# Queries and keys projected head-dim-first, rotated by a shuffle, scored in three row-group products

**Profile.** How to read it: one execution, slowest core, us unless ns; L and a number is a source line. 1 busy time by engine, 2 the same in 40 slices (tenths; PEclk the granted TensorE clock), 3 DMA queues, 4 the chain that set the end, 5 groups by cost and what they waited for, 6 DMA issues and landing times.

```text
span 1542.8 us, 25957 instructions
## 1 busy us (share of the span) xinstructions
PE 1431.6 (93%) x8680; PEld 979.2 (63%) x8680; DVE 1010.6 (66%) x2722; ACT 490.2 (32%) x905; POOL 516.3 (33%) x1000
## 2 busy tenths in 40 slices
PE   5999999698999999999999998999999999999995
PEld 4777777574557655765666566656765576667553
DVE  6777777663875686568656855685668466847682
ACT  2222122112351443135313531353135214431532
POOL 0454444542340343035212521252125213421421
PEclk9989999889999999999999999999999999999997
DMA  6232323244674357335733663366337534752532
GB/s 210 90 109 82 123 82 123 71 127 154 208 249 120 93 191 250 70 96 191 247 70 96 205 233 69 96 211 227 73 102 234 195 74 137 235 169 63 161 113 34
DMA packets 140093, 219.28 MB, mean 142 GB/s; under 512 B 18641, under 2 KB 86225, under 8 KB 139937
## 3 DMA queue, kind: packets, MB, share of 16 engines
q1 hardware_dynamic: 123824, 191.88, 35.8%
q0 software_dynamic: 16144, 25.74, 9.1%
HBM read 183.90 MB, written 33.98 MB: 141 GB/s over the span
## 4 chain that ended last, share of the span: by engine, by line
PE 54%; issue 18%; DVE 3%; ACT 2%; DMA 1%; POOL 1%; DVEq 0%; SPq 0%; POOLq 0%; ACTq 0%
PE ring L1157 8%; PE ea L1134 6%; PE ring L57 6%; PE ring L1237 5%; PE eb L1134 5%; PE ring L1172 5%; PE ring L1186 5%; PE sum_bank L1202 5%; PE o_bank L1202 5%; PE eb L1222 4%; DVE stack_q L1104 2%; ACT stack_q L972 1%; ACT prob L945 1%; DMA wgu<-in_w_up 1%; PE ea L1142 1%
## 5 line engine op out<-in xcount | busy, mean ns | idle before, releaser
L810 POOL TENSOR_TENSOR pool_idle<-pool_zero 128x1 f32<-128x1 f32 x296 | 68.8, 232 | 814.1 <-PE ea L1124 352.8
L1035 DVE CUSTOM_DVE_ANT_0 ring<-ring,mask 128x512 f32<-128x512 f32 (+3 forms) x512 | 234.4, 519 | 55.1 <-issue 55.1
L945 ACT ACTIVATE prob<-ring 128x512 f32<-128x512 f32 x320 | 163.4, 613 | 0.1
L57 PE MATMUL ring<-w_h,xo_h 128*128 128x512 f32 x384 | 155.7, 406 | 2.8 <-DVE xo_l L1058 1.4
L57 PE MATMUL ring<-w_h,xo_l 128*128 128x512 f32 x384 | 152.2, 396 | 0.0
L57 PE MATMUL ring<-w_l,xo_h 128*128 128x512 f32 x384 | 152.1, 396 | 0.0
L77 POOL DMA_INDIRECT slots<-entry,row_u x128 | 135.3, 1057 | 37.3 <-issue 36.5
L1042 DVE RECIPROCAL t<-sum_bank 128x512 f32<-128x512 f32 x32 | 107.4, 3358 | 59.8 <-PE sum_bank L1202 59.1
L1186 PE MATMUL ring<-stack_q,stack_k 98*128 98x512 f32 (+3 forms) x512 | 118.6, 350 | 19.5 <-ACT stack_q L972 10.1
L1157 PE MATMUL ring<-ident,parts 128*96 128x128 f32 x1024 | 123.6, 274 | 8.4 <-POOL parts L857 6.6
L1186 PEld LDWEIGHTS ring<-stack_q,stack_k 98*128 98x128 f32 x512 | 82.2, 188 | 69.0 <-issue 23.5
(11 more groups left out here) (161 smaller groups left out, 2615.0 us busy)
## 6 DMA issues: line engine op xcount, KB each, us to landing
wgu<-in_w_gate SPq DMA_DIRECT2D x64, 768.0 KB, 6.7
wgu<-in_w_up SPq DMA_DIRECT2D x64, 768.0 KB, 8.2
wdn<-in_w_down SPq DMA_DIRECT2D x64, 768.0 KB, 6.0
x_in<-in_x SPq DMA_DIRECT2D x8, 1024.0 KB, 6.0
xn_rows<-xn SPq DMA_DIRECT2D x8, 1024.0 KB, 4.3
out_rows<-y_out SPq DMA_DIRECT2D x32, 256.0 KB, 2.0
qk<-xn_rows SPq DMA_DIRECT2D x8, 1024.0 KB, 12.2
out_rows<-wo_out POOLq DMA_DIRECT2D x8, 1024.0 KB, 10.1
```

What stands on the lines that cost most here:

```text
L57: last = nc.tensor.matmul(out, left(a, c), right(b, c), start=(m == 0), stop=(m == len(terms) - 1))
L945: nc.scalar.activation(to, scores, ACT.Exp, scale=SCALE).then_inc(exp_done, 1)
L1035: last = nc.vector.tensor_tensor_reduce(out=part, in0=part, in1=mask[:, S - width:S], scale=1.0, scalar=-3e38, op0=ALU.add, op1=ALU.max, a ...
```

**Timings so far.**

- time, median of 3: 1544.35 us
- the profiled execution, its span: 1542.8 us
- PE (TensorE) busy: 1431.6 us, 93%
- DVE (VectorE) busy: 1010.6 us, 66%
- ACT (ScalarE) busy: 490.2 us, 32%
- POOL (GpSimd) busy: 516.3 us, 33%
- mean granted TensorE clock: 0.975 of full speed
- chain that ended last: PE 54%, issue 18%, DVE 3%, ACT 2%

**Computes.**

```python
xn = layernorm(x)
q, k, v = (heads(xn @ W.T) for W in (Wq, Wk, Wv))       # 16 heads of 32
q = q * cos + rotate_half(q) * sin                      # the same for k
attn = softmax(causal(q @ k.T / sqrt(32)))
x = x + (attn @ v) @ Wo.T + ffn(xn)                     # ffn: a shared expert, and 64 routed experts of capacity 64
```

**Modification.** Queries and keys are projected with the weights as the stationary operand, so that they come out with the head dim on partitions: four heads of 32 fill the 128 partitions, tokens lie along the free axis. The rotation's swap of halves is a VectorE shuffle within each 32 partitions. ScalarE rounds the result to float32r (high), VectorE subtracts (low). This is done for all four groups before the first score. The side-by-side layout, its transposes and their copies are gone. Each score is three products with 32 rows of contraction; the four heads of a group use four different row groups of the array and four different PSUM banks, so that a unit of scores takes the whole ring. The peak is added in T by a fourth product with two rows. There are three units of four banks instead of ten pieces for S and for T. The expert's gate-and-up product is cut into two halves around the second T unit, and its transposes move behind the first S unit of the next group. The causal mask is applied once for four heads. The projected output is staged in the buffer of the probabilities, and the next sequence's rows are loaded at the start of a sequence into a buffer of their own.

```diff
-SPLIT = 3 * HD
-SHIFT = SPLIT + 2
+SWAP = [(p + HD // 2) % HD for p in range(HD)]
...
-        qk = sb("qk", [P, 2, NT, H])
+        x_rows = sb("x_rows", [P, NT, H])
+        qk = [sb(f"qk_{a}", [P, 2, NG, S], F32R) for a in "hl"]
+        by_cos = sb("by_cos", [P, 2, S])
+        by_sin = sb("by_sin", [P, 2, S])
         v = sb("v", [P, NT, H])
-        t1 = sb("t1", [P, H])
-        t2 = sb("t2", [P, H])
-        parts = sb("parts", [P, 2, NT, GH, SPLIT], F32R)
-        stacks = [sb(f"stack_{a}", [P, GH, S], F32R) for a in "qk"]
         prob = sb("prob", [P, GH, PW])
-        wo_out = sb("wo_out", [P, NT, H])
+        wo_out = prob[:, :, 0:H]
...
+        def units(width):
 
             full, three, two, one = (sorted(range(NT), key=lambda t: -width[t]))
-            out = []
-            for hh in range(2):
-                out.append([(hh, full, 0, width[full])])
-                out.append([(hh, three, 0, width[three]), (hh, one, width[three], width[one])])
-            out.append([(hh, two, hh * width[two], width[two]) for hh in range(2)])
-            return out
-
-        S_PIECES = [(pair, piece) for pair in range(2) for piece in s_pieces([P * (t + 1) for t in range(NT)])]
-        S_N = len(S_PIECES)
-        S_PARTS = (range(0, 4), range(4, 7), range(7, S_N))
-        T_PIECES = s_pieces([P * (NT - t) for t in range(NT)])
-        EXPS = len(T_PIECES)
+            return [[(full, 0, width[full])], [(three, 0, width[three]), (one, width[three], width[one])],
+                    [(two, 0, width[two])]]
+
+        S_UNITS = units([P * (t + 1) for t in range(NT)])
+        T_UNITS = units([P * (NT - t) for t in range(NT)])
+        UN = len(S_UNITS)
+        BANKS = UN * GH
...
+                def causal(g, u):
+
+                    pool.wait_ge(exp_done, START + BANKS * (NG * i + g) + GH * (u + 1))
                     take_wait()
-                    for h in (2 * pair, 2 * pair + 1):
-                        for view in (prob[:, h, 0:1024].rearrange("p (a b) -> p a b", a=2)[:, :, 0:P],
-                                     prob[:, h, 896:1152].rearrange("p (a b) -> p a b", a=2)):
-                            nc.gpsimd.affine_select(out=view, in_=view, compare_op=ALU.is_ge, fill=0.0, base=0,
-                                                    pattern=[[0, 2], [1, P]], channel_multiplier=-1)\
-                                .then_inc(masked, 1)
-
-                duplicate(0)
+                    for t, _, _ in T_UNITS[u]:
+                        view = prob[:, :, KOFF[t]:KOFF[t] + P]
+                        nc.gpsimd.affine_select(out=view, in_=view, compare_op=ALU.is_ge, fill=0.0, base=0,
+                                                pattern=[[0, GH], [1, P]], channel_multiplier=-1).then_inc(masked, 1)
...
+                def exps(g, u):
+                    if u == 0:
+                        act.wait_ge(pv_done, START + NG * i + g)
+                        if g == 0:
+                            act.wait_ge(added, FIRST + 16 * ADDS * i)
+                    first = T_UNITS[u][0][0]
+                    width = sum(w for _, _, w in T_UNITS[u])
                     for h in range(GH):
-                        act.wait_ge(*full(i, "stack", g, h, 0))
-                        nc.scalar.activation(stacks[0][0:SPLIT, h], bank_of("stack", g, h, 0)[0:SPLIT, :],
-                                             ACT.Copy).then_inc(q_ready, 1)
-
-                def exps(g, pair):
-                    if pair == 0:
-                        act.wait_ge(pv_done, START + NG * i + g)
-                    for m, piece in enumerate(T_PIECES):
-                        act.wait_ge(*full(i, "t", g, pair, m))
-                        hh, t, _, width = piece[0]
-                        scores = bank_of("t", g, pair, m)[:]
-                        if piece[-1][0] == hh:
-
-                            to = prob[:, 2 * pair + hh, KOFF[t]:KOFF[t] + S]
-                        else:
-                            to = prob[:, 2 * pair:2 * pair + 2, KOFF[t]:KOFF[t] + width]
-                            scores = scores.rearrange("p (h n) -> p h n", h=2)
-                        nc.scalar.activation(to, scores, ACT.Exp, scale=SCALE).then_inc(exp_done, 1)
...
+                for g in range(NG):
+                    for j in range(2):
+                        n = 2 * (NG * i + g) + j
+                        act.wait_ge(turned_ready, START + n + 1)
+                        nc.scalar.activation(qk[0][:, j, g], by_sin[:, j], ACT.Copy).then_inc(qk_hi, 1)
+                for t in range(NT):
...
+                    exps(g, 1)
+                    exps(g, 2)
                     if next_pair:
                         expert_tanh(i, g + 1)
-                    exps(g, 1)
-                    if g < NG - 1:
-                        stack(g + 1)
-                    if next_pair:
                         expert_turned(i, g + 1)
...
+                def rope(g):
+
+                    n = 2 * (NG * i + g)
+                    tiles = [bank_of("qk", g, j) for j in range(2)]
+                    dve.wait_ge(qk_ready, START + n)
+                    for j in range(2):
+                        dve.wait_ge(*full(i, "qk", g, j))
+                        nc.vector.tensor_tensor(by_sin[:, j], tiles[j][:], sin[:], ALU.mult).then_inc(sin_done, 1)
+                    for j in range(2):
+                        nc.vector.tensor_tensor(by_cos[:, j], tiles[j][:], cos[:], ALU.mult).then_inc(rope_read, 1)
+                    dve.wait_ge(sin_done, START + n + 2)
+                    nc.vector.memset(idle[:, BANKS * NG + g:BANKS * NG + g + 1], 0.0)
+                    for j in range(2):
+                        nc.vector.stream_shuffle(by_sin[:, j], by_sin[:, j], SWAP).then_inc(swap_done, 1)
+                    for j in range(2):
+                        dve.wait_ge(swap_done, START + n + j + 1)
+                        nc.vector.tensor_tensor(by_sin[:, j], by_cos[:, j], by_sin[:, j], ALU.add)\
+                            .then_inc(turned_ready, 1)
+
+                def rope_low(g):
+
+                    n = 2 * (NG * i + g)
+                    for j in range(2):
+                        dve.wait_ge(qk_hi, START + n + j + 1)
+                        nc.vector.tensor_tensor(qk[1][:, j, g], by_sin[:, j], qk[0][:, j, g].bitcast(F32), ALU.subtract)\
+                            .then_inc(qk_ready, 1)
...
+                    for u, unit in enumerate(S_UNITS):
+                        for h in range(GH):
+                            m = GH * u + h
+                            dve.wait_ge(*full(i, "s", g, u, h))
+
+                            nc.vector.memset(idle[:, BANKS * g + m:BANKS * g + m + 1], 0.0)
+                            for t, col, width in unit:
+                                part = bank_of("s", g, u, h)[:, col:col + width]
+                                last = nc.vector.tensor_tensor_reduce(
+                                    out=part, in0=part, in1=mask[:, S - width:S], scale=1.0, scalar=-3e38,
+                                    op0=ALU.add, op1=ALU.max, accum_out=peak[:, t, h:h + 1])
+                            last.then_inc(s_read, 1)
...
-                def stack(g):
-                    for h in range(GH):
-                        for j in range(2):
-                            pe.wait_ge(part_dup, START + 4 * NG * i + 4 * g + 2 * j + h // 2 + 1)
-                            pe.wait_ge(part_lo, START + 2 * NG * i + 2 * g + j + 1)
-                            b = acquire("stack", g, h, j)
-                            for t in range(NT):
-                                last = nc.tensor.transpose(b[0:SPLIT, t * P:(t + 1) * P],
-                                                           parts[:, j, t, h].bitcast(F32), ident[:])
-                            last.then_inc(ring_full, 1)
...
+                def project_turned(g, j):
+                    b = acquire("qk", g, j)
+                    three_products(nc, b[:], lambda a, k: w_parts[a][:, j, k, g * P:(g + 1) * P],
+                                   lambda a, k: xo[a][:, k], range(KC)).then_inc(ring_full, 1)
+
+                def scores(g, u):
+
+                    if u == 0:
+                        pe.wait_ge(qk_ready, START + 2 * (NG * i + g + 1))
+                    pieces = S_UNITS[u]
+                    for n, (t, col, width) in enumerate(pieces):
+                        for h in range(GH):
+                            b = acquire("s", g, u, h) if n == 0 else bank_of("s", g, u, h)
+                            rows = slice(h * HD, (h + 1) * HD)
+                            nc.tensor.matmul(b[:, col:col + width], qk[0][rows, 0, g, t * P:(t + 1) * P],
+                                             qk[0][rows, 1, g, 0:width], start=(n == 0), stop=False,
+                                             skip_group_check=True)
+                        for p, q in ((0, 1), (1, 0)):
+                            for h in range(GH):
```

(141 more changed lines are left out.)

112 lines of the change are left out of this document (22 added, 90 removed).

**Outcome.** New time over old: 1.0158, so slower.

The kernel after took 1566.86 us (median of 4 runs, 1563.44 to 1568.70), the kernel before 1543.84 us beside it. The ratio is 1.0158, 95% interval 1.0137 to 1.0179: slower, by about 23 us. The prediction was 1510 us, range 1465 to 1570, and faster.

What follows compares the result with a forecast made beforehand. TensorE was taken to bound the loop, VectorE close behind. About 9.5 us saved by a sequence's groups, the last saving less, and 4.4 us lost in rotation left about 5 us in each of 8 sequences: 1504 us, likeliest 1510, range 1465 to 1570.

Steps and rivals of the forecast that it cites:

- the sum over a sequence's groups: Loop over sequences: groups at 22 us each save about 9.5 us in a sequence, the last group saving less.
- a lower clock in the new stalls: New stalls of the changed kernel: a lower clock there was named but not priced; likeliest time put at 1510, not 1504 us.
- the tiling modes: Changes of tiling mode on TensorE: named beside the lower clock and not priced; likeliest time 1510, not 1504 us.
- The groups: From a group's first S product to the next group's: 22 us estimated in place of 24.8 us.
- the threefold assumed: S and T products: row groups overlap about threefold, so TensorE needs about what it needs now.
- small bubbles: After each unit of scores, which takes the whole ring: small waits appear, given no separate size.
- The rotation: First projection to first peak: ten VectorE passes of about 0.69 us for each of four groups, 35.5 us, 4.4 us lost.
- The way to the other side: Scores: row groups overlap only twofold or weight loads queue, 4 us more in 32 groups, near 1620 us; slower had 0.27.

**Why the prediction was wrong.**

**The main cause.** The changed kernel rotates the queries and keys of all four head groups on VectorE, 6.49 us a group, before the first peak is taken. TensorE ends its projections 7 us ahead of that peak and is then busy for only 1.60 of 5.70 us; its granted clock falls to 0.50 (1.2 GHz), and the first value projections behind that stretch run at half speed, with scores, peaks and copies queued behind them. Filling that stretch with 22 products that nobody uses brought the kernel from 1566.9 to 1542.6 us, level with the kernel before: the low clock costs at least 24 us, as much as was lost. At least, because one value projection in a sequence still ran at 0.55 there. What else the change costs around the first group is about paid for by what the later groups gain and by a stall that went away. Cutting the rotation to one of its products removed both the idle stretch and the late first peak, and the kernel took 1503.6 us. That run leaves out six of VectorE's ten passes a group, work that any form of this change has to do somewhere, so its 63 us are the price of these passes where they stand, not what another place for them would give.

**The step that failed: the sum over a sequence's groups.** The prediction took "about 9.5 us saved in a sequence" from four groups at an estimated 22 us, the first group like the others. Measured, a sequence took 3.4 us more from its first peak to its output projection (812.6 us in place of 785.4 over the eight). The first group is not like the others. From its first peak to its shift transposes it went from 11.17 to a mean of 17.64 us in sequences 1 to 7, and 49.9 us were lost there over the eight sequences. In the other groups TensorE has the last group's sums and values and an expert's product to put between the units of scores; in the first it has three value projections, which take banks of the same ring. Each unit of scores fills all four banks, so a value projection waits for a peak and the next unit for the copy of the values: in one sequence TensorE waited 0.43, 0.86 and 0.48 us for peaks and 0.32 and 0.37 us for copies. In the kernel before, one score piece took one bank, and the same projections ran beside the peaks without a wait over 0.2 us. The Trainium skill, "TensorEngine Tiling (Array Packing)", section "Gotcha 1: PSUM Pressure", has row tiles write to different banks at a time; here each of a unit's four heads has a bank of its own, which is the whole ring. No run here tried a unit of fewer heads.

The alternation and the clock can be told apart. The stretch from first peak to shift transposes in one sequence of the kernel before, of the run with the rotation cut to its cosine product, and of the kernel after (windows: length; busy time and instructions of PE, of TensorE's weight loads, DVE, ACT and POOL; clock; DMA):

```profile
967.18:978.35 11.17, 10.96 (x50) 8.63 (x50) 7.88 (x45) 1.19 (x2) 1.63 (x2) 1.00 0.13 19
504.21:518.45 14.24, 11.59 (x73) 8.38 (x73) 7.87 (x46) 1.19 (x2) 3.13 (x3) 1.00 0.15 20
973.15:991.04 17.89, 15.43 (x73) 11.11 (x73) 7.88 (x46) 1.19 (x2) 3.44 (x5) 0.75 0.12 16
```

At full clock the new order takes 14.2 us, 3.0 more than before, and TensorE idles for 2.65 us of it in place of 0.21. The rest, from 14.2 to the mean of 17.6 us, is the low clock: TensorE idles no longer, but is busy for 15.43 us in place of 11.59. Over the seven later sequences that is about 21 us for the alternation and 24 us for the clock; the first sequence lost another 4.6 us. About 15 of the 49.9 us came back when the idle stretch was filled (151.6 to 137.0 us over the sequences).

**The clock was named and not priced.** The prediction said that "a lower clock in the new stalls" was left out, and moved its likeliest time by 6 us for it and the tiling modes together. The clock's part measured 24 us or more, and it could be moved about. With the value projections ahead of the scores the kernel took 1559.0 us: the alternation was gone, projection to first shift transposes fell from 49.8 to 45.7 us, but the idle time now lay behind the first scores, the clock there was 0.50, and the next group took 27.1 us in place of 23.4. Filling that stretch as well gave 1535.8 us, faster than before.

**The groups: right in direction, too large.** One group took 24.84 us before and 23.4 to 23.5 us after where the clock held, not 22. The transposes of 3.86 us did leave, and the row groups overlap fourfold, better than the threefold assumed. The rest went into waits that the prediction called small bubbles: in one group TensorE waited 0.38 us for the peak's copy, 0.55 us for exponentials, 0.61 us for the expert's gate and 0.38 us for a peak, 1.9 us together. Over the sequences the groups gained 26.2 us.

**The rotation: right in direction, too large.** The prediction had the first peak 35.5 us after the first projection; it came after 32.1 us (30.5 before, from starts alike in both traces; the 31.1 us of the prediction ends at the read-out of the first peak, not at its start). A group's ten passes took 6.49 us, 0.65 us each with all waits, where 0.69 us and waits on ScalarE beside it had been taken. The loss was 12.0 us over the sequences, not 35.

**What was not forecast.** A stall of 2.3 to 2.7 us after the first row transposes, in five sequences of the kernel before, is not in the kernel after; the stretch from these transposes to the first projection took 16.4 us less over the eight. Putting the load of the rows back to its late place did not bring it back (1564.5 us), so the early load is not the reason; the reason stays open. Without this gain the kernel after would have taken near 1583 us by the same sum, so it is luck that the measured time lies inside the stated range.

**The way to the other side that the prediction named**, row groups that overlap only twofold, did not occur. (Its sum was off as well: 4 us in each of 32 groups on top of 1504 us make 1632 us, not 1620.)

**What to carry to other kernels.**

Before moving work from TensorE to another engine, list the stretches in which TensorE will then wait, one by one, the first pass of each loop apart from the steady ones, and price the work behind each wait at the lower clock too: here 5.7 us of near idleness per sequence cost at least 24 us in all, about what the later groups gained (26 us). Where independent products exist (the value projections here), order them so that they lie in such a stretch, and look where the idle time goes then. When a unit of work takes every buffer of a ring, whatever else shares that ring is serialised with it: here 3.0 us a sequence at full clock.

**What was not expected of the hardware.**

- Useless products made a kernel 24 us faster: 22 products of 512 columns per sequence, 5.3 us of TensorE, held the clock at 1.00 for the value projection behind them, which had run at 0.50.
- Four row groups of 32 rows ran float32r products truly side by side: a set of four with 512 columns started every 0.23 to 0.24 us.
- The stall at the head of the loop's later passes, 2.70 us with no releaser in the profile, is absent from the kernel after, and no run here shows why.
